# Projections of a graph attention kernel: the next batch's normalised input from a turned copy of x, by GpSimd, in place of TensorE transposes

**Trace summary.** How to read it: one execution, slowest core, us unless ns; L and a number is a source line. 1 busy time by engine, 2 the same in 40 slices (tenths; PEclk the granted TensorE clock), 3 DMA queues, 4 the chain that set the end, 5 groups by cost and what they waited for, 6 DMA issues and landing times.

```text
span 3819.0 us, 85989 instructions
## 1 busy us (share of the span) xinstructions
PE 3774.8 (99%) x33280; PEld 2578.2 (68%) x33280; DVE 2538.1 (66%) x5124; ACT 2166.6 (57%) x3607; POOL 1313.2 (34%) x1158
## 2 busy tenths in 40 slices
PE   7999999999999999999999999999999999999998
PEld 6888888888876666666666666666666666666665
DVE  5344433443438777777777777777777777777775
ACT  3232232222317766667666676666766767667674
POOL 0000000000005445444454444544445444454443
PEclk9999999999999999999999999999999999999999
DMA  6544545445455555555555555555555555555552
GB/s 237 194 184 162 199 179 183 184 170 192 187 171 155 152 149 160 148 155 156 148 160 148 155 156 148 161 147 155 155 149 160 147 156 155 149 159 148 155 155 87
DMA packets 295023, 617.84 MB, mean 162 GB/s; under 512 B 29201, under 2 KB 61969, under 8 KB 294673
## 3 DMA queue, kind: packets, MB, share of 16 engines
q1 hardware_dynamic: 294672, 613.01, 53.2%
HBM read 411.57 MB, written 201.33 MB: 160 GB/s over the span
## 4 chain that ended last, share of the span: by engine, by line
PE 70%; DVE 0%; DMA 0%; issue 0%; ACT 0%; DVEq 0%; SPq 0%
PE o_ps L765 25%; PE s_ps L736 19%; PE t_ps L750 15%; PE y_ps L777 10%; DMA k_hl<-qk_scratch 0%; DVE probs L672 0%; DVE pT L683 0%; DVE xy L696 0%; ACT probs L630 0%; DVE oT_lo L690 0%; ACT oT_hi L645 0%; DVE low L672 0%; DVE recip L678 0%; DVEq L60 0%; SPq L60 0%
## 5 line engine op out<-in xcount | busy, mean ns | idle before, releaser
L604 POOL TENSOR_SCALAR probs<-probs,recip 128x1024 f32<-128x1024 f32 x1024 | 1154.6, 1128 | 2473.0 <-DVE recip L678 2473.0
L672 DVE CUSTOM_DVE_ANT_0 probs<-s_ps,mask 128x1024 f32<-128x1024 f32 x1024 | 1245.9, 1217 | 60.2 <-PE s_ps L736 60.1
L630 ACT ACTIVATE probs<-probs,low 128x1024 f32<-128x1024 f32 x1024 | 1182.6, 1155 | 2.0 <-DVE low L672 1.9
L636 ACT COPY pT<-t_ps 128x512 f32<-128x512 f32 x1024 | 602.2, 588 | 779.6 <-PE t_ps L750 769.6
L683 DVE COPY pT<-t_ps 128x512 f32<-128x512 f32 x1024 | 697.8, 681 | 513.1 <-PE t_ps L750 494.4
L765 PE MATMUL o_ps<-pT,v_sb 128*64 128x512 f32 x4096 | 992.8, 606 | 0.9 <-DVE pT L683 0.9
L750 PEld LDWEIGHTS t_ps<-ident,probs 64*128 64x128 f32 x16384 | 631.7, 138 | 489.1 <-issue 419.2
L750 PE MATMUL t_ps<-ident,probs 64*128 64x64 f32 x16384 | 701.4, 225 | 5.8 <-DVE pT L683 4.5
L736 PE MATMUL s_ps<-k_hl,q_hh 64*128 64x512 f32 x4096 | 684.7, 412 | 6.1 <-PEq L94 4.2
L765 PEld LDWEIGHTS o_ps<-pT,v_sb 128*64 128x64 f32 x4096 | 249.5, 136 | 365.6 <-issue 339.6
L363 DVE SCALAR_TENSOR_TENSOR lo_out<-qk_ps,bqk,hi_out 128x1024 fp32r<-128x1024 f32 x128 | 164.3, 1284 | 434.7 <-ACT hi_out L274 434.7
(11 more groups left out here) (60 smaller groups left out, 3867.3 us busy)
## 6 DMA issues: line engine op xcount, KB each, us to landing
k_hl<-qk_scratch SPq DMA_DIRECT2D x512, 256.0 KB, 4.5
qk_scratch<-hi_out SPq DMA_DIRECT2D x128, 512.0 KB, 2.6
qk_scratch<-lo_out SPq DMA_DIRECT2D x128, 512.0 KB, 2.6
q_hh<-qk_scratch SPq DMA_DIRECT2D x256, 256.0 KB, 4.0
q_ll<-qk_scratch SPq DMA_DIRECT2D x256, 256.0 KB, 4.2
v_sb<-v_scratch SPq DMA_DIRECT2D x128, 512.0 KB, 4.2
v_scratch<-v_out SPq DMA_DIRECT2D x64, 512.0 KB, 2.9
xy<-in_x SPq DMA_DIRECT2D x128, 256.0 KB, 2.6
```

Of the source, the lines that this page charges most:

```text
L604: nc.gpsimd.tensor_scalar(probs[:, j, :], probs[:, j, :], recip[:, j:j + 1], 1.0, ALU.mult, ALU.mult).then_inc(normed, 1)
L630: nc.scalar.activation(probs[:, j, :], probs[:, j, :], ACT.Exp, bias=low[:, j:j + 1], scale=-1.0, accum_out=total[:, j:j + 1]).then_inc(ex ...
L636: nc.scalar.copy(pT[:, slot, hd, :, (2 * qt + 1) * HD:(2 * qt + 2) * HD], t_ps[1][:, :].rearrange("p (t n) -> p t n", t=T)).then_inc(kept[ ...
L672: nc.vector.tensor_tensor_reduce(probs[:, j, :], s_ps[k % 2][:, :], mask[:, qt, :], 1.0, 3.0e38, ALU.add, ALU.min, low[:, j:j + 1]).then_i ...
```

**Starting point.**

| what | value |
|---|---|
| median of 3 runs | 3818.89 us (3817.6 to 3819.69) |
| the profiled execution's own time | 3820.75 us |
| its span | 3819.0 us |
| granted TensorE clock | 0.998 of full speed |
| TensorE busy | 3774.8 us (99%) |
| VectorE busy | 2538.1 us (66%) |
| ScalarE busy | 2166.6 us (57%) |
| GpSimd busy | 1313.2 us (34%) |
| moved by DMA | 617.84 MB, 162 GB/s on average |

**Reference program.**

```python
h = jnp.maximum(_layernorm(x, axis=-1), 0.0)          # no gain, no offset
q, k, v = (h @ Wq + bq), (h @ Wk + bk), (h @ Wv + bv)  # split into 8 heads
scores = einsum('bqhd,bkhd->bhqk', q, k) / sqrt(64)
scores = scores + (1.0 - adj) * -1e9
attn = softmax(scores, axis=-1)
out = x + (einsum('bhqk,bkhd->bqhd', attn, v).reshape(b, n, d) @ Wo + bo)
```

**Patch.** x is also handed over with its last two axes exchanged. While batch b is projected, SyncE loads this turned layout of batch b + 1 into `xT`; VectorE still takes the statistics from the untouched layout, two steps earlier than before; the means and the reciprocal deviations of the 1024 tokens are stored to DRAM and read back broadcast over all partitions (`row_bc`); GpSimd subtracts and multiplies `xT` in place, in two halves of 512 tokens; ScalarE and VectorE take the high and low parts of its Relu after each v tile. Only the first batch is still turned on TensorE. To make room, `v_out` becomes two parts of two tiles each, and the second slot of the q and k buffers of the attention stage is allocated in that stage.

```diff
 project_stage: scratch buffers
+        V_PARTS = 4
+        VT = T // V_PARTS
...
-        v_out = sb("v_out", [P, PAIRS, T, P], F32)
+        xT = sb("xT", [P, C, sh.N], F32)
+        row_bc = sb("row_bc", [P, 2, sh.N], F32)
+        v_out = sb("v_out", [P, 2, PAIRS, VT, P], F32)
...
-        LN_AT = 4
+        LN_AT = 2
+        H_OPS = 2 * C
...
 SyncE
             def load_x(b):
-                sp.wait_ge(h_turned, b * T)
                 sp.dma_start(xs[:, :, :], x[b].rearrange("(t p) n -> p t n", p=P)).then_inc(x_loaded, 16)
+            def load_turned(b):
+                if isinstance(b, int) and b == 0:
+                    sp.wait_ge(w_lo_made, 4)
+                else:
+                    sp.wait_ge(hT_lo_made, b * T + T)
+                sp.dma_start(xT[:, :, :], x_turned[b + 1].rearrange("(c p) n -> p c n", p=P)).then_inc(xT_loaded, 16)
+            def store_rows(b):
+                sp.wait_ge(ln_steps, b * LN_OPS + LN_OPS)
+                with nc.allow_non_contiguous_dma(reason="two vectors of 1024"):
+                    sp.dma_start(stat_d[b + 1, 0].rearrange("(t p) -> p t", p=P), mv[:, :, 0]).then_inc(stat_stored, 16)
+                    sp.dma_start(stat_d[b + 1, 1].rearrange("(t p) -> p t", p=P), rstd[:, :]).then_inc(stat_stored, 16)
+            def load_rows(b):
+                sp.wait_ge(stat_stored, b * 32 + 32)
+                after(sp, h_scaled, b * H_OPS)
+                for i in range(2):
+                    sp.dma_start(row_bc[:, i, :], stat_d[b + 1, i].rearrange("(a n) -> a n", a=1).partition_broadcast(P)).then_inc(rows_loaded, 16)
             def step(b, left):
...
+                if left:
+                    load_turned(b)
                 for j in range(J):
+                    if left and j == LN_AT + 1:
+                        store_rows(b)
+                    if left and j == LN_AT + 3:
+                        load_rows(b)
+                    if left >= 2 and j == LN_AT + 2:
+                        load_x(b + 2)
...
                 for i in range(V_PARTS):
-                    ts = slice(i * (T // V_PARTS), (i + 1) * (T // V_PARTS))
-                    sp.wait_ge(v_made, b * T + ts.stop)
-                    sp.dma_start(v_d[b, :, :, ts.start * P:ts.stop * P].rearrange("a p n -> p a n"),
-                                 v_out[:, :, ts, :].rearrange("p a t n -> p a (t n)")).then_inc(v_stored, 16)
-                if left >= 2:
-                    load_x(b + 2)
+                    sp.wait_ge(v_made, b * T + (i + 1) * VT)
+                    sp.dma_start(v_d[b, :, :, i * VT * P:(i + 1) * VT * P].rearrange("a p n -> p a n"),
+                                 v_out[:, i % 2].rearrange("p a t n -> p a (t n)")).then_inc(v_stored[i % 2], 16)
+            sp.wait_ge(h_turned, T)
             load_x(1)
             batches(sp, B, step)
...
 GpSimd
+            def normalise(b):
+                pool.wait_ge(xT_loaded, b * 16 + 16)
+                wait_apart(pool, rows_loaded, b * 32 + 32, pool_passed)
+                for h, cols in halves():
+                    for c in range(C):
+                        nc.gpsimd.tensor_tensor(xT[:, c, cols], xT[:, c, cols], row_bc[:, 0, cols], ALU.subtract).then_inc(less_mean, 1)
+                    wait_apart(pool, less_mean, b * H_OPS + (h + 1) * C, pool_passed)
+                    for c in range(C):
+                        nc.gpsimd.tensor_tensor(xT[:, c, cols], xT[:, c, cols], row_bc[:, 1, cols], ALU.mult).then_inc(h_scaled, 1)
...
 ScalarE
-            def relu_ln(b, tiles):
-                act.wait_ge(ln_steps, (b - 1) * LN_OPS + LN_OPS)
-                relus(tiles)
+            def next_hi(b, t):
+                act.wait_ge(v_ready, b * T + (t + 1))
+                act.wait_ge(h_scaled, b * H_OPS + C * (t // (T // 2) + 1))
+                cols = slice(t * P, (t + 1) * P)
+                nc.scalar.activation(hT_hi[:, :, cols], xT[:, :, cols], ACT.Relu).then_inc(hT_hi_made, 1)
...
-                    if left and j > LN_AT:
-                        relu_ln(b + 1, range(T)[3 * (j - LN_AT - 1):3 * (j - LN_AT)])
                 if left:
                     for t in range(T):
-                        turned_hi(b + 1, t)
+                        next_hi(b, t)
...
 VectorE
             def layer_norm(b):
+                after(dve, stat_stored, 32 * (b - 1))
                 norms(range(T), ln_steps, (b - 1) * LN_OPS, sqrt_made, b)
+            def next_lo(b, t):
+                dve.wait_ge(hT_hi_made, b * T + T + (t + 1))
+                cols = slice(t * P, (t + 1) * P)
+                nc.vector.scalar_tensor_tensor(out=hT_lo[:, :, cols], in0=xT[:, :, cols], scalar=0.0,
+                                               in1=hT_hi[:, :, cols].bitcast(F32), op0=ALU.max,
+                                               op1=ALU.subtract).then_inc(hT_lo_made, 1)
...
-                    if left and j in (LN_AT - 2, LN_AT - 1):
+                    if left and j < LN_AT:
...
-                after(dve, v_stored, b * 64)
                 for t in range(T):
+                    part = t // VT
+                    if t % VT == 0:
+                        after(dve, v_stored[part % 2], b * (16 * V_PARTS // 2) + 16 * (part // 2))
                     dve.wait_ge(v_ready, b * T + (t + 1))
...
                     if left:
-                        turned_lo(b + 1, t)
+                        next_lo(b, t)
...
 TensorE
                     mm.then_inc(v_ready, 1)
-                    if left:
-                        turn(b + 1, t)
...
 attend_stage and kernel: one tensor for each slot, a turned copy of x as an input
-            sb("q_hh", [P, 2, 2, BANK], F32R),
-            sb("q_ll", [P, 2, 2, BANK], F32R),
-            sb("k_hl", [P, 2, 2, sh.N], F32R),
+            [sb("q_hh0", [P, 2, BANK], F32R)],
+            [sb("q_ll0", [P, 2, BANK], F32R)],
+            [sb("k_hl0", [P, 2, sh.N], F32R)],
...
+    turned = _np.ascontiguousarray(_np.transpose(inputs["x"], (0, 2, 1)))
```

More of the change, by code:

```diff
@@ L77, in load_qk @@
     if n < 4:
-        sp.dma_start((q_hh, q_ll)[low][tops[h], slot].bitcast(F32),
+        sp.dma_start((q_hh, q_ll)[low][slot][tops[h]].bitcast(F32),
                      qk_d[b, pair, (QHI, QLO)[low], :, half * BANK:(half + 1) * BANK]
@@ L81, in load_qk, with project_stage @@
     else:
-        sp.dma_start(k_hl[tops[h], slot, :, low * BANK:(low + 1) * BANK].bitcast(F32),
+        sp.dma_start(k_hl[slot][tops[h], :, low * BANK:(low + 1) * BANK].bitcast(F32),
                      qk_d[b, pair, (KHI, KLO)[low], :, h * BANK:(h + 1) * BANK]
                      .rearrange("(h p) n -> p h n", h=2)).then_inc(qk_loaded[slot], 16)
-def project_stage(nc, sh, ctx_outer, io, scratch, keep, early):
+def project_stage(nc, sh, ctx_outer, io, scratch, x_turned, keep, early):
     x, adj, Wq, bq, Wk, bk, Wv, bv, Wo, bo = io
-    qk_d, v_d = scratch
+    qk_d, v_d, stat_d = scratch
     mask, Wo_hi, Wo_lo, bo_bc, ident = keep
@@ L151, in project_stage @@
         qk_stored = [sem(f"qk_stored{i}") for i in range(2)]
-        v_stored = sem("v_stored")
-        v_flat = v_out[:, :, :, :].rearrange("p a t n -> p (a t n)").rearrange("p (w c n) -> p w c n", w=2, c=C)
+        v_stored = [sem(f"v_stored{i}") for i in range(2)]
+        xT_loaded = sem("xT_loaded")
+        stat_stored = sem("stat_stored")
+        rows_loaded = sem("rows_loaded")
+        less_mean = sem("less_mean")
+        h_scaled = sem("h_scaled")
+        pool_passed = sem("pool_passed1")
+        w_flat = xT[:, :, :].rearrange("p c n -> p (c n)").rearrange("p (w c n) -> p w c n", w=2, c=C)
         W_raw = [a[:, :, :].bitcast(F32).rearrange("p a n -> p (a n)").rearrange("p (c n) -> p c n", c=C)
-                 for a in (hi_out, lo_out)] + [v_flat[:, 0], v_flat[:, 1]]
+                 for a in (hi_out, lo_out)] + [w_flat[:, 0], w_flat[:, 1]]
         W_scale = [-1.0 / 8.0, 1.0, 1.0, 1.0]
@@ L191, in load_x @@
             def load_x(b):
-                sp.wait_ge(h_turned, b * T)
                 sp.dma_start(xs[:, :, :], x[b].rearrange("(t p) n -> p t n", p=P)).then_inc(x_loaded, 16)
-            V_PARTS = 4
+            def load_turned(b):
[14 more added lines that the diff above has]
+                    sp.dma_start(row_bc[:, i, :], stat_d[b + 1, i].rearrange("(a n) -> a n", a=1).partition_broadcast(P)).then_inc(rows_loaded, 16)
             def step(b, left):
@@ L222, in _ @@
                 sp.wait_ge(qk_stored[i], 32 * (J // 2) * B)
-            sp.wait_ge(v_stored, 16 * V_PARTS * B)
+            for i in range(2):
+                sp.wait_ge(v_stored[i], 16 * (V_PARTS // 2) * B)
         @block.gpsimd
@@ L230, in _, with step @@
                                     pattern=[[-1, P]], channel_multiplier=1).then_inc(ident_made, 1)
+            def normalise(b):
[7 more added lines that the diff above has]
+                        nc.gpsimd.tensor_tensor(xT[:, c, cols], xT[:, c, cols], row_bc[:, 1, cols], ALU.mult).then_inc(h_scaled, 1)
+            def step(b, left):
```

(24 more changed lines are left out.)

**Outcome.** New time over old: 1.0272, so slower.

The changed kernel takes 3922.12 us (median of 5 runs, 3920.19 to 3926.7) against 3819.2 us before (here the median of 5 runs), a ratio of 1.0272 with a 95% interval of 1.0259 to 1.0285: slower by 103 us, where 51 us faster was forecast.

What follows compares the result with a forecast made beforehand. The prediction took TensorE to bound the kernel in the projections. From 3818.9 us it took 58 us for the transposes and added 7 us of charges, giving 3768 us, with a range of 3756 to 3798 us.

Steps and rivals of the forecast that it cites:

- Taking the transposes out is worth 58 us: In the projections, 15 batches of 16 lose 8 x 0.48 us of transposes each, 58 us straight off TensorE's path.
- the 7 us charged in all: Added cost: some for the first batch's turned x (2 MB), some for stores that queue behind the small words.
- The words take 4 to 12 us as a delay of the rows: In the projections, the means and scales, 2048 words of 4 bytes, take 4 to 12 us through memory.
- a vector of 512 words: Basis for the words' delay: 512 words of 4 bytes took up to 11.8 us to land behind other loads.
- its way to the other side: Small words hold up hi_out and lo_out stores, rows come late, TensorE stalls 6 us per batch: 3851 us; slower had 0.08.
- The broadcasts take 4 us, so that GpSimd starts 34 to 38 us into the batch: In each projection batch, the rows' broadcasts take 4 us after the words' delay; GpSimd then starts at 34 to 38 us.
- 21 us: In each projection batch, the layer norm's means and scales, moved two projections earlier, are ready about 21 us in.
- GpSimd's halves are needed by about 49 and 60 us into the batch: TensorE stalls through VectorE's order only if halves come after these times; expected after 44 to 48 and 54 to 58 us.
- 20 us were in the sum: In each projection batch, GpSimd's 16 passes at 1.27 us each were to take 20 us.

**Why the prediction was wrong.**

The main cause of the measured outcome is the store of the two row vectors as 2048 words of 4 bytes. In each of 15 batches they hold up the DMA queue for about 12 us, and everything issued behind them waits: stores of the q and k steps that land in 2.6 us without them take 13 us. With two vectors of the same size stored in 256 pieces of 32 bytes (in another order, so that the values met the wrong tokens) the kernel took 3795.6 us instead of 3922.1 us, and with the 2 MB load of x also moved behind the broadcasts 3766.1 us, 53 us faster than before. With every value in its place, by another layout of the x load, the short stores alone gave 3801.8 us.

**Taking the transposes out is worth 58 us: right.** A middle batch took 69.1 us before, and with both edits (short stores, the load moved) 65.3 us, the sum of its matmuls at full pace; over 15 batches that is 58 us. That kernel's 3766.1 us is 5 us above 3818.9 - 58 = 3761. So the 7 us charged in all, for the first batch and for stores that queue, were of the right size, but only for that kernel; in its first batch TensorE had two gaps, 3.7 us together.

**The words take 4 to 12 us as a delay of the rows, and the stores behind them are worth a part of 7 us in all: this is the step that failed.** The rows landed near the upper bound (10.5 to 12.0 us), so that number was not far off. What it was charged for was. It came from a vector of 512 words whose 11.8 us were put down to the loads ahead of it, and the sum let it delay the rows on their way to GpSimd and almost nothing else. The trace shows a hold-up of all that follows: from 592 to 604 us of the timeline 62 GB/s are moved, while 4 KB packets behind the words take about 2.4 us each instead of 0.16 us, and for the next 14 us the backlog is worked off at 400 GB/s. The stores that stand behind do not free `hi_out` in time, and ScalarE waited 306 us for them in total. That loses 6.2 us of a middle batch in its q and k steps, or 93 us over 15 batches by this estimate, against a part of 7 us. With GpSimd's passes cut to 8 of 512 columns, so that little but this loss is left, the kernel took 3852.4 us, 91 us above 3761. The prediction had this as its way to the other side, at 6 us a batch in all and with a chance of 8 in 100; the batch read here lost 10.2 us in all, with the late rows and the late broadcasts.

The Trainium skill, "DMA: Bandwidth & Descriptors", section "Rules for kernel authors", says that a last dimension that isn't contiguous becomes one descriptor per element. The packet counts agree: storing the rows in longer pieces took away 26880 packets, exactly 15 x (2048 - 256).

**The broadcasts take 4 us, so that GpSimd starts 34 to 38 us into the batch: wrong, they took 12.4 us, and it started after 47 us.** The change issues a 2 MB load of x in front of them, and with the backlog of the words they wait for both. (The prediction's terms, 21 us, 4 to 12 us and 4 us, add up to 29 to 37 us. Its lower bound of 34 us comes out all the same, since SyncE issues the broadcasts behind the stores of the fifth step: with the rows landing in 1.4 us they went out 30 us into the batch.) Moving that load behind the broadcasts, with the words left as they were, gave 3839.0 us. With the words gone and the load left in front, the broadcasts still took 8.2 us and the kernel 29 us more than with both edits; with both they took 5.2 us, and GpSimd started 36 us into the batch.

**GpSimd's halves are needed by about 49 and 60 us into the batch: right.** With the short stores alone they came after 49.4 and 61.2 us and a batch lost 1.6 us; with both edits they came after 46.4 and 58.3 us, and it lost nothing. The delay reaches TensorE through VectorE's order of work, in which a late half blocks the next value tile: in the changed kernel TensorE waited 79.8 us for value tiles to be taken out. The passes themselves took 22 us, where 20 us were in the sum. GpSimd's length by itself was not the cause: with its passes cut to 8 columns of 512 the kernel still took 3852.4 us.

**The clock was not in the sum.** The changed kernel's TensorE ran the same instructions as the one with both edits and was busy 51 us longer (3771.3 against 3720.2 us). In the value tiles of one batch the granted clock was 0.76 and 0.75 over two stretches of 7 us, after idle gaps of 2.7 and 2.5 us, with matmuls every 0.43 us for 0.23 us. So of the 152 us between the two spans about a third is TensorE at its lower level, behind the stalls, and the rest is idle time.

The three single edits of the changed kernel (short stores, the load of x moved, GpSimd's passes cut) gave back 126.5, 83 and 70 us, 279 us together where only 156 us lie between it and the kernel with the first two. They shorten one chain (words, load, broadcasts, passes), so each gives back time that another one would have given back too. Their sum says nothing; the combination does.

**What to carry to other kernels.**

A vector that goes through memory word by word is to be charged as a delay of everything behind it in the queue, by its pieces and not by its bytes: here 4 KB in 1024 words took 10.5 to 12 us, and in 128 pieces 1.4 us. Give a transfer that something waits for its place in front of bulk that is needed only a batch later. Where engines are handed buffers in turn, write down by when each must land, as was done here for GpSimd's halves, and do it also for the stores that free a buffer.

**What the runs showed of the hardware.**

- 2048 words of 4 bytes, written from SBUF to DRAM, held up the queue for about 12 us, though they are 8 KB in all; an estimate from that, with the words spread evenly over 16 engines, is 0.09 us a word. The words' own packets have some 7 ns each on record: the time shows on the 4 KB packets behind them, at about 2.4 us each instead of 0.16 us.
- VectorE and GpSimd slowed each other in the value tiles. `hT_lo`, which reads two operands in SBUF, took 0.68 us with GpSimd idle and up to 1.83 us beside its passes, and these went from 1.26 us up to 1.80 us. The Trainium skill, "GPSIMD Engine Reference", section "Key points", names contention for VectorE's instructions with two inputs in SBUF; this trace agrees. It cost nothing where the halves came in time.
- Behind idle gaps of 2.7, 2.5 and, in a later batch, 1.9 us TensorE's matmuls came at half pace, every 0.43 us (the last of these with a granted clock of 0.50 from 1064 to 1067 us).
